# A vision tower with attention and eight experts: rearranging the stage between the images and the expert tiles

### Which function is being tuned?

```python
h = tokens(x)                                   # layernorm of the patches, product, class token
h = h + attention(layernorm(h))                 # 12 heads, softmax
# the experts, on xf = layernorm(h), N = 64 * 197 = 12608 tokens
capacity = int(1.25 * N / E)                    # E = 8
probs = softmax(xf @ switch_w + switch_b)
prob_max, routes = max(probs), argmax(probs)
sort_idx = lexsort((-prob_max, routes))         # by expert, then by falling probability
rank = place of the token among those of its expert
keep = rank < capacity
o = gelu(xf @ w1[e] + b1[e]) @ w2[e] + b2[e]    # e = routes
out = where(keep, o, xf) * prob_max
h = h + out
```

### What was edited?

The expert number and the probability no longer go through HBM (`pflat`, `eb`): VectorE and ScalarE copy them eight times side by side (`again`), and 24 products with the identity put them into PSUM in the layout of the experts. The bisection does not start at (0, 1): counts at five powers of two give the start and 23 rounds follow. The first bias `b1` is split into two f16 parts for all experts at once and written to `w1s` by way of HBM, so that each expert has one conversion and one subtraction fewer. The 16 end marks behind the regions (`padrec`) are issued by ScalarE instead of SyncE. The first two tiles are normalised, split and (the first) transposed while the tables are still being made; the keep flags and the base sum of a tile are computed three steps later; GpSimd no longer waits for the last scatter ahead of the barrier.

```diff
--- before.py
+++ after.py
...
-STEPS = 29
+STEPS, POWERS = 23, 5
...
-        prow = sb("prow", [IMAGES, 2, TOK])
+        rec = sb("rec", [P, 2, 2, REC])
+        idx = sb("idx", [P, 2, 2], U32)
+        again = sb("again", [P, 2, 2, 4, P])
         ps = ctx.enter_context(nc.psum_tensor("ps", [P, 8, 512], F32))
...
-        eb = sb("eb", [P, 2, CHUNK])
         pe_e = sb("pe_e", [P, CHUNK])
         scr = sb("scr", [P, CHUNK])
-        tie = sb("tie", [P, CHUNK])
         tied = sb("tied", [P, CHUNK])
-        one788 = sb("one788", [P, CHUNK])
         counting.close()
...
 
         @block.sync
         def _(sp):
-            sp.wait_ge(S["prow"], 6)
-            sp.dma_start(pflat.rearrange("a i n -> i a n"), prow[:, :, :]).then_inc(S["pf_out"], 16)
             early_done(sp)
             sp.dma_start(c3[:, :], consts3).then_inc(S["c3_in"], 16)
-            sp.wait_ge(S["pf_out"], 16)
-            for e in range(EXPERTS):
...
+            sp.dma_start(b1c[:, :], b1.rearrange("e (a n) -> (e a) n", a=16)).then_inc(S["c3_in"], 16)
...
             def weights(e):
                 q = e % 2
-                wait(sp, S["f_hi"], 4 * (e - 1))
-                wait(sp, S["f_lo"], 4 * (e - 1))
+                wait(sp, S["f_hi"], 3 * (e - 1))
+                wait(sp, S["f_lo"], 3 * (e - 1))
...
-                for r in (64, 96):
-                    sp.dma_start(f1[r:r + 1, q, 2, :], b1[e:e + 1, :]).then_inc(S[f"f_in{q}"], 16)
                 sp.dma_start(f2[:, q, :, :], w2[e].rearrange("(f p) d -> p f d", p=P)).then_inc(S[f"f_in{q}"], 16)
             weights(0)
             weights(1)
+            sp.wait_ge(S["plan"], PLAN["b1_lo"])
+            sp.dma_start(bflat.rearrange("s (p n) -> p s n", p=P), b1s[:, :, :]).then_inc(S["b1_out"], 16)
+            sp.wait_ge(S["f_zero"], 3)
+            for r in (0, 32):
+                sp.dma_start(fb2[r:r + 1, :, :], b2.rearrange("(a e) d -> a e d", a=1)).then_inc(S["b2_in"], 16)
+            sp.wait_ge(S["b1_out"], 16)
+            for i, r in enumerate((64, 96)):
...
-            for q in range(2):
-                sp.wait_ge(S[f"sc_done{q}"], 16 * IMAGES)
-            sp.wait_ge(S["plan"], PLAN["tails"])
-            for e in range(EXPERTS):
-                end = sp.value_load(tails[0:1, e:e + 1], min_val=0, max_val=DUMMY - PT)
-                for t in range(2):
-                    sp.dma_start(records[bass.ds(end + t * P, P), :], padrec[:, :]).then_inc(S["tail_out"], 16)
             for e in range(2, EXPERTS):
                 weights(e)
             sp.wait_ge(S["tail_out"], 32 * EXPERTS)
             sp.wait_ge(S["pad_out"], 32)
-            sp.wait_ge(S["plan"], PLAN["cut_cnt"])
+            sp.wait_ge(S["plan"], PLAN["rows"])
 
...
         @block.gpsimd
         def _(pool):
-            for q in range(2):
-                pool.wait_ge(S[f"sc_done{q}"], 16 * IMAGES)
             pool.drain().then_inc(S["early"], 1)
             early_done(pool)
-            for a in (f1[:, 0, 2, :], f1[:, 1, 2, :]):
-                pool.memset(a, 0.0).then_inc(S["f_zero1"], 1)
+            pool.memset(padrec[:, :], 0.0).then_inc(S["f_zero"], 1)
             pool.memset(fb2[:, :, :], 0.0).then_inc(S["f_zero"], 1)
-            pool.wait_ge(S["f_zero1"], 2)
-            pool.wait_ge(S["f_zero"], 1)
-            pool.memset(padrec[:, :], 0.0).then_inc(S["f_zero"], 1)
+            pool.wait_ge(S["f_zero"], 2)
+            pool.memset(w1s[64:P, :, 3 * FF:4 * FF], 0.0).then_inc(S["f_zero"], 1)
+            pool.wait_ge(S["f_zero"], 3)
             pool.memset(st4[:, :, :, :, :], 0.0).then_inc(S["st4_zero"], 1)
-            pool.wait_ge(S["f_zero"], 2)
             pool.wait_ge(S["st4_zero"], 1)
             pool.memset(st4[:, :, :, 0, D:256:32].rearrange("p a t c -> p (a t) c"), 1.0).then_inc(S["st4"], 1)
-            pool.wait_ge(S["c3_in"], 16)
...
             def lows(e):
                 q = e % 2
-                pool.wait_ge(S["f_hi"], 4 * (e + 1))
+                pool.wait_ge(S["f_hi"], 3 * (e + 1))
...
                 pool.tensor_tensor(hi1[0:64, 3 * FF:4 * FF], f1[0:64, q, 1, :], hi1[0:64, 2 * FF:3 * FF], ALU.subtract).then_inc(S["f_lo"], 1)
-                pool.wait_ge(S["f_lo"], 4 * e + 2)
-                pool.tensor_tensor(hi1[96:P, 3 * FF:4 * FF], f1[96:P, q, 2, :], hi1[96:P, 3 * FF:4 * FF], ALU.subtract).then_inc(S["f_lo"], 1)
-                pool.wait_ge(S["f_lo"], 4 * e + 3)
...
+            pool.wait_ge(S["padrec"], 1)
+            for e in range(3):
+                lows(e)
             pool.wait_ge(S["b2_hi"], 1)
-            pool.wait_ge(S["padrec"], 1)
+            pool.wait_ge(S["f_lo"], 9)
             pool.tensor_tensor(b2s[32:64, :, :], fb2[32:64, :, :], b2s[32:64, :, :], ALU.subtract).then_inc(S["b2_lo"], 1)
             pool.wait_ge(S["b2_lo"], 1)
-            lows(0)
-
-            for e in range(1, EXPERTS):
+            for e in range(3, EXPERTS):
                 lows(e)
...
-                if within(s, 0):
-
+                if within(s, 3):
+
+                    o = (r + 5) % 8
...
                     pool.tensor_tensor(two(5), two(2), two(3), ALU.mult).then_inc(S["kept"], 1)
...
+                    pool.tensor_tensor(keepp[:, (r + 1) % 4, 1, :], prob, keepp[:, (r + 1) % 4, 0, :], ALU.subtract).then_inc(S["kept"], 1)
...
@@ -1349,17 +1340,34 @@
...
         @block.scalar
         def _(act):
+            act.wait_ge(S["pall"], 2 * IMAGES)
+            for t in range(2):
+                act.activation(again[:, 1, t, :, :].rearrange("p i (e c) -> p i e c", e=EXPERTS),
+                               pall[:, 1, t, :].rearrange("p (c i) -> p i c", i=4).unsqueeze(2).broadcast_to([P, 4, EXPERTS, 16]), ACT.Copy).then_inc(S["prob"], 1)
             act.drain().then_inc(S["early"], 1)
             early_done(act)
-            act.wait_ge(S["b2_in"], 32)
-            act.activation(b2s[:, :, :], fb2[:, :, :], ACT.Copy).then_inc(S["b2_hi"], 1)
+            for h in range(2):
+                act.wait_ge(S["pt_ps"], 2 * h + 2)
+                act.activation(tied[:, 2 * TOK * h:2 * TOK * (h + 1)], ps[:, h, 0:2 * TOK], ACT.Copy).then_inc(S["prob"], 1)
+            act.wait_ge(S["c3_in"], 32)
+            act.activation(b1s[:, 0, :], b1c[:, :], ACT.Copy).then_inc(S["prob"], 1)
             for e in range(EXPERTS):
                 q = e % 2
-                act.wait_ge(S[f"f_in{q}"], 96 * (e // 2 + 1))
+                if e == 2:
+                    for a in range(2):
+                        act.wait_ge(S[f"sc_done{a}"], 16 * IMAGES)
+                    act.wait_ge(S["padrec"], 1)
+                    act.wait_ge(S["plan"], PLAN["tails"])
+                    for n in range(EXPERTS):
+                        end = act.value_load(tails[0:1, n:n + 1], min_val=0, max_val=DUMMY - PT)
+                        for t in range(2):
+                            act.dma_start(records[bass.ds(end + t * P, P), :], padrec[:, :]).then_inc(S["tail_out"], 16)
+                    act.wait_ge(S["b2_in"], 32)
+                    act.activation(b2s[:, :, :], fb2[:, :, :], ACT.Copy).then_inc(S["b2_hi"], 1)
+                act.wait_ge(S[f"f_in{q}"], 64 * (e // 2 + 1))
                 hi1, hi2 = w1s[:, e, :], w2s[:, e, :].rearrange("p (f s d) -> p f s d", f=FT, s=2)
                 act.activation(hi1[:, 0:FF], f1[:, q, 0, :], ACT.Copy).then_inc(S["f_hi"], 1)
                 act.activation(hi1[:, 2 * FF:3 * FF], f1[:, q, 1, :], ACT.Copy).then_inc(S["f_hi"], 1)
-                act.activation(hi1[64:P, 3 * FF:4 * FF], f1[64:P, q, 2, :], ACT.Copy).then_inc(S["f_hi"], 1)
                 act.activation(hi2[:, :, 0, :], f2[:, q, :, :], ACT.Copy).then_inc(S["f_hi"], 1)
...
         def _(pe):
             pe.wait_ge(S["pall"], 2 * IMAGES)
             pe.wait_ge(S["route"], 12 * IMAGES)
+            pe.drain().then_inc(S["early"], 1)
             for a in range(2):
-                for t in range(2):
-                    pe.transpose(ps[0:IMAGES, a, t * P:(t + 1) * P], pall[:, a, t, :], ident).then_inc(S["pt_ps"], 1)
-            pe.drain().then_inc(S["early"], 1)
+                for i in range(4):
+                    row = ps[:, 6 * a + i // 2, TOK * (i % 2):TOK * (i % 2 + 1)]
+                    of = lambda t, n: again[0:n, a, t, i, :]
+                    pe.wait_ge(S["prob" if a else "plan"], 2)
+                    pe.matmul(row[:, 1:1 + P], of(0, P), ident, start=True, stop=True)
+                    pe.matmul(row[:, 1 + P:TOK], of(1, REST), ident[0:REST, 0:REST], start=True, stop=True)
+                    pe.matmul(row[:, 0:1], of(1, REST + 1), ident[0:REST + 1, REST:REST + 1], start=True, stop=True).then_inc(S["pt_ps"], 1)
             early_done(pe)
...
             pe.wait_ge(S["plan"], PLAN["vals"])
             total(ps[:, 5, 0:2 * PAIRS], onef[:, :], vals[:, 0:2, :].rearrange("p a n -> p (a n)"), "sums")
+            pe.wait_ge(S["plan"], PLAN["power4"])
+            total(ps[:, 4, 9:9 + POWERS], block_sum, powers[:, :], "sums")
...
+            expert = {}
+
```

(167 more changed lines are left out.)

37 lines of the change are left out of this document (13 added, 24 removed).

### What does the profiler show before the change?

How to read it: one execution, slowest core, us unless ns; L and a number is a source line. 1 busy time by engine, 2 the same in 40 slices (tenths; PEclk the granted TensorE clock), 3 DMA queues, 4 the chain that set the end, 5 groups by cost and what they waited for, 6 DMA issues and landing times. The chain is left out here.

```text
span 1884.1 us, 64783 instructions
## 1 busy us (share of the span) xinstructions
PE 1650.8 (88%) x19502; PEld 1277.5 (68%) x19503; DVE 1456.5 (77%) x4070; ACT 1281.1 (68%) x2417; POOL 1352.6 (72%) x2419
## 2 busy tenths in 40 slices
PE   6489999999999999999999999998622799999998
PEld 5357666676766767666676766765412689999997
DVE  5578888888888888888888888887358566666664
ACT  2367777777777777777777777775324567777774
POOL 5547777777777777777877777774258677777775
PEclk9689999999999999999999999998655899999999
DMA  6222222223222222222223222220074221111110
GB/s 142 55 47 54 72 59 60 69 52 76 53 63 66 57 72 52 71 58 61 68 52 76 52 67 62 58 54 21 14 177 128 53 59 54 55 54 51 53 56 21
DMA packets 132746, 118.78 MB, mean 63 GB/s; under 512 B 11600, under 2 KB 126143, under 8 KB 132683
## 3 DMA queue, kind: packets, MB, share of 16 engines
q1 hardware_dynamic: 121067, 98.38, 21.8%
q0 software_dynamic: 11616, 19.61, 3.0%
HBM read 86.81 MB, written 35.59 MB: 65 GB/s over the span
## 5 line engine op out<-in xcount | busy, mean ns | idle before, releaser
L1038 DVE TENSOR_REDUCE mx<-ps 128x4 f32<-128x788 f32 x384 | 374.9, 976 | 32.1 <-PE ps L820 19.1
L554 ACT ACTIVATE pt<-ps 128x788 f32<-128x788 f32 x384 | 317.9, 828 | 86.7 <-PE ps L740 86.5
L712 PE MATMUL ps<-wfs,xs 121*128 121x193 f16 x3072 | 307.5, 251 | 2.0 <-issue 1.9
L712 PEld LDWEIGHTS ps<-wfs,xs 121*128 121x128 f16 x3072 | 253.5, 99 | 33.9 <-issue 32.7
L1580 DVE TENSOR_TENSOR hl<-hf,hh 128x512 f16<-128x512 f32 x171 | 119.1, 696 | 147.6 <-ACT hh L1375 147.6
L1455 PE MATMUL ps<-xt,w1s 128*128 128x256 f16 x1710 | 198.7, 275 | 2.2 <-issue 2.2
L1346 POOL DMA_INDIRECT out_dram<-orow,xr x114 | 150.3, 1318 | 65.2 <-issue 51.6
L686 PE MATMUL ps<-wst,t 128*128 128x384 f16 (+1 forms) x1280 | 193.8, 290 | 3.4 <-DVE rb L1045 3.4
L755 PE MATMUL ps<-pt,va 128*32 128x197 f32 (+1 forms) x3072 | 170.2, 339 | 19.2 <-ACT pt L554 18.8
L740 PE MATMUL ps<-q2t,kms 64*128 64x197 f16 x1536 | 133.4, 250 | 56.5 <-ACT pt L554 53.9
L1455 PEld LDWEIGHTS ps<-xt,w1s 128*128 x1710 | 164.8, 98 | 24.1 <-issue 3.6
(11 more groups left out here) (249 smaller groups left out, 4158.6 us busy)
## 6 DMA issues: line engine op xcount, KB each, us to landing
xb<-in_xt_dram SPq DMA_DIRECT2D x64, 741.1 KB
xr<-records SPq DMA_DIRECT2D x57, 196.0 KB, 2.5
hp<-hx SPq DMA_DIRECT2D x64, 96.0 KB
hr<-hp SPq DMA_DIRECT2D x64, 96.0 KB
f<-in_L_ffn_w_dram SPq DMA_DIRECT2D x8, 576.0 KB
hp<-hx SPq DMA_DIRECT2D x64, 51.0 KB
hr<-hp SPq DMA_DIRECT2D x64, 51.0 KB
f<-in_L_ffn_w_dram SPq DMA_DIRECT2D x8, 384.0 KB
```

Of the source, the lines that this page charges most:

```text
L554: act.activation(pt[:, :, 2 * u:2 * u + 2, :].rearrange("p k c n -> p c k n"), ps[:, 2:4, 0:2 * TOK].rearrange("p c (k n) -> p c k n", k=2 ...
L712: last = pe.matmul(ps[:, 6, t * 256:t * 256 + D + 1], xs[:, a, k, t * P:(t + 1) * P], wfs[:, w, k, :], start=(k == 0 and j == 0), stop=(k ...
L1038: dve.tensor_reduce(mx[:, :, 2 * u:2 * u + 2].rearrange("p q i -> p i q"), ps[:, 0:2, 0:2 * TOK].rearrange("p i (q n) -> p i q n", q=2), A ...
```

### What were the times without the change?

| | before |
|---|---|
| time, median of 3 runs | 1884.48 us (1883.96 to 1885.46) |
| profiled execution | 1885.9 us |
| its span | 1884.1 us |
| mean granted TensorE clock | 0.943 of full speed |
| TensorE (PE) busy | 1650.8 us, 88% |
| VectorE (DVE) busy | 1456.5 us, 77% |
| GpSimd (POOL) busy | 1352.6 us, 72% |
| ScalarE (ACT) busy | 1281.1 us, 68% |

### What was predicted before the run?

TensorE, 69.72 of 70 us busy, was taken to bound the tile stage; two chains ending near 1453 us start its first expert product 19 to 20 us earlier, all reaching the end: 1865 us, 1858 to 1873.

### Faster or slower?

Change in run time: -0.4%.

| | before | after |
|---|---|---|
| time, median of 15 runs each | 1885.9 us | 1877.35 us |
| lowest and highest | 1883.96 to 1888.31 us | 1873.43 to 1884.99 us |
| ratio | | 0.996 (0.9951 to 0.997) |
| profiled execution | 1885.9 us | 1874.32 us |
| its span | 1884.1 us | 1872.5 us |

The kernel became faster by 8.6 us, and its runs, which lay within 4.4 us of each other, now spread over 11.6 us. The forecast was 1865 us, 1858 to 1873.

What follows compares the result with a forecast made beforehand.

Steps and rivals of the forecast that it cites:

- The start of the tile stage: First expert product, before 1474.40 us, forecast at about 1455 us, 19 to 20 us earlier.
- the last bisection round: Bisection loop: six fewer rounds of 2.2 us save 13 us; loop ends near 1442 instead of 1451.8 us.
- the last weight remainder: GpSimd's last subtraction on the expert weights: forecast near 1450 to 1452 us, before 1467.6 us.
- The 24 products with the identity: Before the bisection: f32 products take about 11 us, nearly all of the 7.5 us eb wait plus saving; 2 us gained.
- The power counts and their sum: Ahead of the bisection rounds: five power counts and their sum cost about 5 us.
- All of it should reach the end: Tile stage, TensorE-limited with unchanged products: the whole 19 to 20 us earlier start shortens the kernel.
- The barrier that was to open some 3 us sooner: Before weight loading: stage starts some 3 us sooner, as early_done no longer waits for the last scatter.
- The weights' chain: Weight loading to first expert product: 13 us fewer subtractions, 3 us earlier start, against a 5 us memset; ends near 1453 us.
- The tail of the table's chain: From the last bisection round to the end of the table's product: 10.7 us before, stays about 11, giving 1453 us.
- The rival, keep flags and base sums three steps later costing each tile 0.45 us: Tile stage: 57 tiles lose 26 us of TensorE's time, kernel ends near 1891 us; slower given 0.05.
- Both chains: Weights, and bisection with table, both lead to the first expert product; both forecast to end near 1453 us.

### Why was the prediction wrong?

The main cause of the measured outcome: the tile stage starts 18.5 us earlier, and about half of that is given back, because the instructions of TensorE's loop over tiles are fetched from memory again in some of its passes, at 6.9 to 8.2 us each. With nothing but 187 idle instructions (semaphore increments that nothing waits for) put ahead of the loop, so that it stands where it had stood within a block of 256 instructions, the changed kernel took 1868.39 us instead of 1877.35. With 256 of them, which leave that place as it is, it took 1877.49 us, so the increments themselves do no good. With nothing but 69 of them put ahead of the loop of the kernel before, it took 1902.79 us instead of 1886.46.

- *The start of the tile stage: right within 1.2 us.* The forecast had the last bisection round near 1442 us, the last weight remainder at 1450 to 1452 us and the first expert product at about 1455 us. The trace has 1440.85, 1453.0 and 1455.92 us. The 24 products with the identity, which bring expert numbers and probabilities into the experts' layout, took from 1368.9 to 1379.3 us, 10.4 us against 11 forecast. That 11 was given without a working: 24 times the 0.77 us it named would be 18.5 us. The probabilities of each expert (`pe_e`) were ready 2.9 us earlier than by the way through HBM (1379.97 against 1382.90 us), not 2. The power counts and their sum cost 4.9 us (from the end of `pe_e` to the first round 10.7 instead of 5.8 us), forecast 5.
- *"All of it should reach the end": the step that failed.* It took the tile stage as untouched, since TensorE was busy 69.72 of 70 us in it and its products did not change, and so put the cost of fetching their instructions at nothing. The products did not change; the place of their instructions did. In the profiled execution the stage grew from 409.7 to 416.6 us: one stall of 4.42 us at a back edge of the loop, then 30 products at the lower clock level (5.32 instead of 3.44 us), while the instruction queue q8 moved nine packets more. With the loop at its old place the stage is 409.7 us long again, and the time of 1868.39 us lies inside the forecast range. The median of 1877.35 us is 9.0 us above that; in the two profiled executions 1.1 us of the difference lies ahead of the stage. The executions of the changed kernel lie 5.0 to 16.6 us above it, which at 7 to 8 us each would be one or two reloads in most; only one of them was profiled, so this is likely and not shown.
- *The barrier that was to open some 3 us sooner did not.* GpSimd no longer waits for the scatters there, but its drain ended only 2.0 us behind the last scatter's instruction (1371.11 to 1373.12 us). Before, the wait and the drain together took 2.8 us, so 0.8 us was gained, and SyncE's first load went out at 1373.13 instead of 1373.31 us, as the last scatter itself came 0.7 us later. The weights' chain ended at 1453.0 us all the same, 1.0 us past the forecast, so other terms of it came out shorter than they were put; which ones was not pursued.
- *The tail of the table's chain was put at 11 us and took 13.6*, mainly because the second tile's normalising, placed inside it, was held up by GpSimd (4.13 instead of 0.66 us). The last round, 1.2 us earlier than forecast, made up for a part.
- *The rival, keep flags and base sums three steps later costing each tile 0.45 us: it did not happen.* With them and with the loop at its old place the stage is 409.7 us long, as before.
- *What the earlier start is made of: the parts can't be priced by their own length.* With the loop at its old place, going back to 29 rounds of bisection cost 6.8 us (1875.14 us) and not the 12 to 13 us that six rounds take. Going back to end marks issued by SyncE, the queue that loads the weights, cost 12.3 us (1880.64 us). Both chains had to become shorter, and they are tied together: GpSimd's work on the weights holds up VectorE's on the table, and the first tiles' records are loaded on SyncE's queue behind the weights.

The Trainium skill states in "Runtime: NRT & Kernel Launch", section "Instruction fetch mechanics", that instructions come in blocks of 16 KiB into a memory of 128 KiB on TensorE, and that a taken branch to a target outside the current window of two blocks forces a fetch before the engine goes on. The traces agree on the blocks (34 packets, 0.56 MB) and on the stall at a back edge. They do not agree on when it comes. By the window a loop of 1601 instructions, 6.25 blocks, would be fetched again at each of its five back edges, and the kernel before had no such stall (the longest "issue" pause of its tile stage was 0.4 us); by the size of the memory, in which its 100 KB fit, it would never be, and with the loop 69 instructions further it was, at one back edge in the changed kernel and at three in the old one.

Still open: why the reload happens in some passes and not in others (of the five back edges the third in the changed kernel's profiled execution, the fourth in that of the kernel with 256 increments, the last three in that of the old kernel with 69), why it moves nine packets for a loop of 6.25, and which places of the loop are safe. Only two places, counted modulo 256, were tried.

### What carries over to other kernels?

Instructions added ahead of a long loop move the loop, and that alone can be worth as much as the change: count the instruction queue's packets against the size of the program, and when more come than it has, move the loop by idle instructions where its engine waits anyway, before judging the change. When runs of a kernel that were even become uneven, look at the back edges of its loops for time that "issue" is named for. And where two chains end together, undo each part alone before pricing it: what one part is worth depends on what is then last.

### What did the runs show of the hardware?

- A reload of a loop of 1601 TensorE instructions moves nine packets of 16 KB; the engine stands still for 4.2 to 4.7 us at the back edge (five stalls in three profiled executions), and the whole costs 6.9 to 8.2 us, since the granted clock falls to the lower level (0.52 of full speed in the 5 us behind the pause, the level of 1.2 GHz) and the next 30 products take 5.32 instead of 3.44 us (in the execution with a cost of 6.9 us).
- Moving the loop of the changed kernel by exactly 256 instructions changed nothing (1877.49 against 1877.35 us, q8 at 44 packets for a program one block longer); moving it by 187 took the reload away (1868.39 us, 35 packets).
- Two VectorE instructions of 128 x 192 f32 took 4.13 us while GpSimd subtracted, and 0.66 us when it was idle. A count of 128 x 788 f32 took 1.03 us in both cases.
- A drain of GpSimd ended 2.0 us behind the last of its indirect DMA instructions when nothing stood between them, and 2.8 us behind it when the DMA's completion was waited for first: leaving the wait out saved 0.8 us.
